# Logits from the projected self rows, turned and split on the chip, instead of from x through a folded weight

**Trace summary.** The page is one execution under the profiler, slowest core; times in us unless marked ns, Lnnn a source line. Parts: engine busy times, 40 slices in busy tenths (PEclk is TensorE's granted clock), DMA queues, the critical chain, the costliest instruction groups (busy, mean ns, idle before and its releaser), DMA issues.

```text
span 347.2 us, 6542 instructions
## 1 busy us (share of the span) xinstructions
PE 336.4 (97%) x2098; PEld 302.5 (87%) x2098; DVE 292.9 (84%) x535; ACT 132.7 (38%) x295; POOL 77.9 (22%) x115
## 2 busy tenths in 40 slices
PE   4999999999999999999999999999999999999996
PEld 3877767989998999899989998999899989998895
DVE  6876974989798989898989888988898889888782
ACT  5886446422423332333333333333333333333321
POOL 8100002112222222222222222222222222222200
PEclk9999999999999999999999999999999999999999
DMA  7997060042225322442144224422442245130201
GB/s 237 366 328 275 1 245 9 14 135 93 91 68 190 122 93 69 173 134 91 60 169 146 78 73 166 149 68 83 162 146 61 98 150 161 63 123 13 80 32 60
DMA packets 22090, 42.30 MB, mean 122 GB/s; under 512 B 4115, under 2 KB 4115, under 8 KB 22076
## 3 DMA queue, kind: packets, MB, share of 16 engines
q1 hardware_dynamic: 22076, 42.12, 35.9%
HBM read 33.53 MB, written 8.39 MB: 121 GB/s over the span
## 4 chain that ended last, share of the span: by engine, by line
PE 59%; DVE 27%; issue 5%; ACT 5%; DMA 2%; DVEq 1%; ACTq 0%; SPq 0%
PE outP L307 25%; PE lgP L307 23%; DVE cond L720 7%; PE auxP L307 4%; PE trP L493 4%; DVE m_sb L742 4%; DVE mx L749 3%; DVE w L770 3%; DVE m_sb L751 3%; PE trP L307 3%; ACT rs_junk L554 2%; ACT xh L551 2%; DVE m_sb L786 2%; DVE vb L708 1%; DMA xT_sb<-in_wqT 1%
## 5 line engine op out<-in xcount | busy, mean ns | idle before, releaser
L904 POOL TENSOR_TENSOR xl<-xT_sb,xh 128x512 fp32r<-128x512 f32 x32 | 41.3, 1291 | 234.5 <-ACT xh L551 234.5
L626 ACT ACTIVATE m_sb<-trP 128x512 f32<-128x512 f32 x32 | 19.1, 598 | 122.3 <-PE trP L493 122.3
L307 PE MATMUL lgP<-g_hi,xh 128*128 (+1 forms) x256 | 61.0, 320 | 0.4 <-DVE m_sb L742 0.3
L307 PE MATMUL lgP<-g_hi,xl 128*128 (+1 forms) x256 | 58.4, 310 | 0.0
L307 PE MATMUL lgP<-g_lo,xh 128*128 (+1 forms) x256 | 58.2, 309 | 0.0
L307 PE MATMUL outP<-ws_hi,xh 128*128 128x512 f32 x128 | 52.8, 412 | 0.0
L307 PE MATMUL outP<-ws_lo,xh 128*128 128x512 f32 x128 | 50.2, 392 | 0.0
L307 PE MATMUL outP<-ws_hi,xl 128*128 128x512 f32 x128 | 50.2, 392 | 0.0
L307 PEld LDWEIGHTS outP<-vblk,m_sb 128*128 128x128 f32 x384 | 47.7, 192 | 2.4
L617 ACT ACTIVATE m_sb<-m_sb 128x640 f32<-128x640 f32 x32 | 23.6, 739 | 63.0 <-DVE m_sb L751 35.2
L307 PE MATMUL outP<-vblk,m_sb 128*128 (+2 forms) x384 | 45.4, 268 | 0.0
(11 more groups left out here) (168 smaller groups left out, 517.7 us busy)
## 6 DMA issues: line engine op xcount, KB each, us to landing
xT_sb<-in_xT SPq DMA_DIRECT2D x32, 256.0 KB, 2.9
x_sb<-in_x SPq DMA_DIRECT2D x32, 256.0 KB, 2.8
out<-m_sb SPq DMA_DIRECT2D x32, 256.0 KB, 2.0
adj_sb<-in_adj SPq DMA_DIRECT2D x8, 880.0 KB, 4.5
xT_sb<-in_wqT SPq DMA_DIRECT2D x6, 256.0 KB, 4.7
xT_sb<-in_wselfT SPq DMA_DIRECT2D x4, 256.0 KB, 4.4
x_sb<-in_wselfT SPq DMA_DIRECT2D x4, 256.0 KB, 4.8
x_sb<-in_wkT SPq DMA_DIRECT2D x4, 256.0 KB, 3.9
```

Source lines behind the costliest of these rows:

```text
L307: return nc.tensor.matmul(o, a, b, start=start, stop=stop, skip_group_check=True)
L626: nc.scalar.activation(wT[:, 0:4 * P], trP[:, 0, :], ACT.Copy).then_inc(tr_copied, 1)
L904: nc.gpsimd.tensor_tensor(xl[:, s, :, :], xT_sb[:, s, :, :], xh[:, s, :, :].bitcast(F32), ALU.subtract).then_inc(xl_ready, 1)
```

**Old kernel.**

| | before |
|---|---|
| measured time, median of 3 | 349.04 us (348.94 to 349.59) |
| span of the profiled execution | 347.2 us |
| TensorE matmul busy | 336.4 us (97%) |
| VectorE busy | 292.9 us (84%) |
| ScalarE busy | 132.7 us (38%) |
| GpSimd busy | 77.9 us (22%) |
| DMA | 42.30 MB, mean 122 GB/s |
| chain that ended last | TensorE 59%, VectorE 27%, issue 5%, ScalarE 5%, DMA 2% |

**Task.**

```python
row_zero = v.sum(-1) == 0
q_exp = where(row_zero, 0, q[:, None, :])
self_feat = concat([v, q_exp], -1) @ W_self.T + b_self          # 4096 rows, 1024 -> 512
output = self_feat
for d in range(2):
    kv = self_feat[:, :20]
    qh = self_feat @ Wq[d].T + bq[d]                            # 16 heads of 32
    kh = kv @ Wk[d].T + bk[d]
    aff = einsum(qh, kh) / sqrt(32)
    aff = where(cond > 0, aff, -9e15) + vb                      # cond, vb: sums over the 11 labels
    w = softmax(aff)                                            # over 20 keys
    output += einsum(einsum(w, kv), Wout[d]) + bout[d]
return v + relu(output)
```

**Modification.** The folds of Wq with W_self are gone. The self rows of a tile are made first, copied out of the accumulator, turned by TensorE and split into a high and a low part; the logits are these times a G made of Wq and the keys alone. So the self rows run two tiles further ahead (four accumulators instead of two, the auxiliary ones are gone). The products of the start on 20 or 40 rows are done in plain fp32 instead of in split parts, and the constants of the logits (the part of q and of the biases) are made from G. Wq, Wk and W_out are loaded unsplit into buffers of their own.

```diff
@@ TensorE, loop
             def step(i, k):
-                following = (i, k + 1) if k + 1 < TPG else (i + 1, 0)
-                logits(*following, following[0] // GPB)
+                i1, k1 = slot_of(i, k + 1)
+                logits(i1, k1, i1 // GPB)
+                if isinstance(i, int) and i == 0 and k == 0:
+                    pe.wait_ge(crow_ready, 1)
                 turned(i, k, vb_next=True, vb_before=True)
-                self_rows(*following)
+                if isinstance(i, int) and i == 0 and k == 0:
+                    pe.wait_ge(vb01_ready, 1)
+                self_rows(*slot_of(i, k + 3), 0, KC // 2)
+                self_turned(*slot_of(i, k + 2), lgP[:, 0, :])
+                self_rows(*slot_of(i, k + 3), KC // 2, KC)
                 values(i, k, i // GPB)
+            def self_turned(i, k, sTP, early=False):
+                t = TPG * i + k
+                pe.wait_ge(snat_ready, t + 1)
+                if early:
+                    free(pe, sf_ready, t)
+                else:
+                    pe.wait_ge(masked, t)
+                for c in range(KC):
+                    last = nc.tensor.transpose(sTP[:, c * P:(c + 1) * P], s_nat[:, k % 2, c * P:(c + 1) * P], ident[:, :])
+                last.then_inc(sT_done, 1)
@@ logits
-                    for a, g in ((xh, g_hi), (xh, g_lo), (xl, g_hi)):
+                for a, g in ((sh, g_hi), (sh, g_lo), (sl, g_hi)):
@@ ScalarE, loop
+            def row_sum(i, k):
                 i2, s = slot_of(i, k)
                 act.wait_ge(x_in[s], 16 * i2 + 16)
                 free(act, rowsum_ready, TPG * i + k)
                 nc.scalar.activation(rs_junk[:, :], x_sb[:, s, :], ACT.Copy,
                                      accum_out=rowsum[:, s:s + 1]).then_inc(rowsum_ready, 1)
+            def self_out(i, k):
+                t = TPG * i + k
+                act.wait_ge(self_done, t + 1)
+                free(act, sT_done, t - 1)
+                nc.scalar.activation(s_nat[:, k % 2, :], outP[k][:, :], ACT.Copy).then_inc(snat_ready, 1)
+            def self_split(i, k, sTP):
+                t = TPG * i + k
+                act.wait_ge(sT_done, t + 1)
+                free(act, lg_done, t - 1)
+                nc.scalar.activation(sh[:, k % 2, :, :], sTP.rearrange("p (c n) -> p c n", c=KC), ACT.Copy)\
+                    .then_inc(sh_ready, 1)
+                free(act, sl_ready, t)
+                nc.scalar.activation(sf[:, :, :], sTP.rearrange("p (c n) -> p c n", c=KC), ACT.Copy)\
+                    .then_inc(sf_ready, 1)
             def turn(i, last):
                 for k in range(TPG):
                     t = TPG * i + k
+                    if not (last and k >= TPG - 2):
+                        self_out(*slot_of(i, k + 2))
+                    if not last:
+                        split_hi(i + 1, k)
+                    if not (last and k >= TPG - 3):
+                        row_sum(i, k + 3)
                     act.wait_ge(tr_done, t + 1)
                     free(act, pv_done, t)
                     nc.scalar.activation(wT[:, 0:4 * P], trP[:, 0, :], ACT.Copy).then_inc(tr_copied, 1)
...
                     if not (last and k >= TPG - 2):
                         act.wait_ge(lg_done, t + 1)
                         nc.scalar.activation(vbT[:, k % 2, :], trP[:, 1, P:2 * P], ACT.Copy).then_inc(vbT_ready, 1)
+                    if not (last and k >= TPG - 2):
+                        self_split(*slot_of(i, k + 2), lgP[:, 0, :])
                     if not (last and k >= TPG - 1):
-                        exponentials(*((i, k + 1) if k + 1 < TPG else (i + 1, 0)))
-                    if not (last and k >= TPG - 3):
-                        split_hi(i, k + 3)
+                        exponentials(*slot_of(i, k + 1))
@@ GpSimd, loop
-                    if not (last and k >= TPG - 3):
-                        split_lo(i, k + 3)
+                    if not last:
+                        split_lo(i + 1, k)
+                    if not (last and k >= TPG - 2):
+                        self_rest(*slot_of(i, k + 2))
@@ TensorE, start (the folds of Wq with W_self)
-            def fold_w(d, c):
-                n = d * KC + c
-                cs = slice(c * P, (c + 1) * P)
-                passes(foldP[n % 4], [(wq_hi[d][:, f, cs], wq_lo[d][:, f, cs], w1_hi[:, f, :], w1_lo[:, f, :])
-                                      for f in range(KC)]).then_inc(m_done, 1)
```

More of the change, by code:

```diff
@@ L62, with build @@
 NCOLS = C_BB + 1
-def build(nc, x, xT, x20, adj, wselfT, w1, wqT, wkT, woT, cols, bout, out):
+def build(nc, x, xT, x20T, adj, wselfT, wq, wkT, woT, cols, bout, out):
     G = x.shape[0]
@@ L111, in build @@
         bout_sb = sb("bout_sb", [B + 1, ND, F])
[L112 to L124, removed]
+        m_flat = wq_sb[:, :, :].rearrange("p a b -> p (a b)")
         rep_f = m_flat[:, 0:HM]
@@ L193, in build @@
         LABELS = (0, 3, 9, L)
[L197 to L217, removed]
+        folds = [(c, ic) for c in range(KC) for ic in range(KC)]
+        CK = 4 * DM
         def slot_of(i, k):
@@ L226, in free @@
                 eng.wait_ge(s, n)
-        folds = [(ic, c) for ic in (0, KC, *range(1, KC)) for c in range(KC)]
-        MIDDLE = 7
-        vb01P = trP[:, 0, 256:256 + 2 * P]
+        vb01P = outP[3][:, 0:2 * P]
         block = ctx.enter_context(nc.Block())
@@ L249, in _ @@
-            sp.wait_ge(part_lo, len(pieces))
+            sp.dma_start(vcq[:, 0:KC, 0:N20], x20T).then_inc(x20_in, 16)
+            sp.dma_start(cols_sb[:, :], cols).then_inc(cols_in, 16)
+            for n in range(KC):
+                sp.dma_start(wraw[:, n, :], wselfT[n * P:(n + 1) * P, :]).then_inc(ws_in[n], 16)
+            sp.dma_start(xT_sb[:, 0, :, :], xT[0, 0]).then_inc(xT_in[0], 16)
+            for n in range(KC, 2 * KC):
+                sp.dma_start(wraw[:, n, :], wselfT[n * P:(n + 1) * P, :]).then_inc(ws_in[n], 16)
@@ new lines, in _ @@
+            for n in range(ND * KC):
+                sp.dma_start(wk_sb[:, n, :], wkT[n // KC, n % KC * P:(n % KC + 1) * P, :]).then_inc(wk_in[n], 16)
+                if n == 1:
+                    sp.dma_start(xT_sb[:, 1, :, :], xT[0, 1]).then_inc(xT_in[1], 16)
+            sp.wait_ge(rep_ready, 2)
+            for n in range(ND * KC):
+                sp.dma_start(wq_sb[:, n, :], wq[n // KC, n % KC * P:(n % KC + 1) * P, :]).then_inc(wq_in, 16)
+            sp.dma_start(xT_sb[:, 2, :, :], xT[0, 2]).then_inc(xT_in[2], 16)
@@ new lines, in _ @@
+            sp.dma_start(adj_sb[:, :, :, :], adj[0]).then_inc(adj_in, 16)
+            for k in range(2):
+                sp.dma_start(x_sb[:, k, :], x[0, k]).then_inc(x_in[k], 16)
+            sp.wait_ge(bout_zeroed, 1)
+            sp.dma_start(bout_sb[B:B + 1, :, :], bout).then_inc(bout_in, 16)
+            sp.wait_ge(s20_done, 1)
+            sp.wait_ge(ws_hi_ready, KC)
+            sp.wait_ge(ws_lo_ready, KC)
+            for n in range(ND * KC):
+                sp.dma_start(wraw[:, n, :], woT[n // KC, n % KC * P:(n % KC + 1) * P, :]).then_inc(wo_in[n // KC], 16)
@@ L250, in _ @@
+            sp.dma_start(xT_sb[:, 3, :, :], xT[0, 3]).then_inc(xT_in[3], 16)
+            for k in range(2, TPG):
+                sp.dma_start(x_sb[:, k, :], x[0, k]).then_inc(x_in[k], 16)
             for k in range(TPG):
-                sp.dma_start(xT_sb[:, k, :, :], xT[0, k]).then_inc(xT_in[k], 16)
-                sp.dma_start(x_sb[:, k, :], x[0, k]).then_inc(x_in[k], 16)
+                sp.wait_ge(xl_ready, k + 1)
+                sp.dma_start(xT_sb[:, k, :, :], xT[1, k]).then_inc(xT_in[k], 16)
@@ L254, in _ @@
+            sp.wait_ge(gc_copied, KC)
+            sp.dma_start(gcl[:, :, :], gc6[B + 1:2 * (B + 1), :, :]).then_inc(gcl_in, 16)
             sp.wait_ge(vblk_zeroed, 1)
[L255 to L269, removed]
             for d in range(ND):
@@ L277, in _, with turn @@
                             .then_inc(vblk_in, 16)
+                if d == 0:
+                    sp.wait_ge(gc_ready, 3)
+                    for r, part in enumerate((gc_hi, gc_lo)):
+                        for b in range(B):
+                            sp.dma_start(rep[VB_Z + r:VB_Z + r + 1, b, :].bitcast(F32), part[b:b + 1, b, :].bitcast(F32))\
+                                .then_inc(rep_in, 16)
+                        sp.dma_start(rep[VB_Z + 2 + r:VB_Z + 3 + r, :, :].bitcast(F32), part[B:B + 1, :, :].bitcast(F32))\
+                            .then_inc(rep_in, 16)
+            sp.wait_ge(crow_ready, 2)
+            for b in range(B):
+                sp.dma_start(vblk[Z_ROW:Z_ROW + 1, b, :], crow[b:b + 1, :]).then_inc(vblk_in, 16)
+                sp.dma_start(vblk[Z_ROW + 1:Z_ROW + 2, b, :], crow[B:B + 1, :]).then_inc(vblk_in, 16)
             sp.wait_ge(adj_used, 1)
             sp.dma_start(adj_sb[:, :, :, :], adj[1]).then_inc(adj_in, 16)
-            def turn(i, more, more_adj):
+            def turn(i, more, more_xT, more_adj):
                 for k in range(TPG):
-                    if more:
```

(190 more changed lines are left out.)

350 lines of the change are left out of this document (97 added, 253 removed).

**Estimate beforehand.** The prediction took TensorE to bound the loop, VectorE following closely, and after the change a full round of waits per tile. It added 45 to 50 us over 28 tiles, less 9, for about 384 us, range 361 to 396.

**Outcome.** Change in run time: +17.9%.

| | before | after |
|---|---|---|
| measured time, median | 348.99 us | 412.53 us |
| ratio to before (95% interval) | 1 | 1.1786 (1.1738 to 1.1834) |
| span of the profiled execution | 347.2 us | 410.3 us |
| first turn of the weights at | 74.86 us | 87.34 us |
| a tile, first to 29th turn (28 steps) | 8.73 us | 10.47 us |

The change loses in each part of the run. Of the 63.1 us that the span grows, the loop has 48.8 (28 x 1.74), the start 12.5 and the end 1.8. The 29th turn of the kernel before began at 319.18 us in its chain of waits. TensorE is busy 87% of the span (97% before), VectorE 67% (84%): TensorE's busy time grew by 20 us, VectorE's fell by 16, so most of what was added is waiting. Some executions of a kernel are over 1.5% slower than its fastest, at a lower granted clock; the ratio and the times of the experiments leave them out (after: 410.63, 412.08 and 412.98 us).

What follows compares the result with a forecast made beforehand.

Steps and rivals of the forecast that it cites:

- Each tile waits for a full round: Loop: finish, x load, row sum, copies, split, exponentials, sums, next finish take 10.3 to 10.5 us against 8.7, over 28 tiles.
- The wide cap reduction hides inside the wait for the load: Loop, VectorE: the wide cap reduction was to fit inside the wait for the load; no separate size given.
- By work alone the loop would go to 9.0 us a tile, near 350 us: Loop: TensorE gains four 128-column turns, 0.44 us a tile; by work alone 9.0 us a tile, near 350 us in all.
- I credit 6 us: Start: two weight folds go, small products run in full fp32, a longer chain of row copies comes; 6 us saved.
- 2 to 3 us at the end: End of the kernel: 2 to 3 us saved, since no self rows are left to do there.

**Why the prediction was wrong.**

The prediction said 384 us (361 to 396); measured were 412.53. The direction was right, and the total of the loop, by luck; the start and the end were not. The terms as written add up to 385 to 390 (349, plus 45 to 50 for the loop, less 9 for the start and the end), so that 384 itself is a slip of some us.

**The main cause of the slowdown is the loop, which went from 8.73 to 10.47 us a tile, 48.8 us in all (45 to 50 were forecast). It has four parts.** First the granted clock, 7 us: it was 0.96 in the last four groups of the changed kernel's profiled execution, and in a kernel with the same loop, and one load of the start moved, it stayed at 1.00 and the loop took 10.23 us a tile. Then the order on ScalarE, 0.48 x 28 = 13 us: with the row sum put back behind the exponentials the loop takes 9.75, also at 1.00. Then the shared bank, 0.54 x 28 = 15 us: with the self rows besides turned into another bank, which needs no wait for VectorE's cap of the logits, the loop takes 9.21. The rest to 8.73 is 0.48 x 28 = 13 us, with TensorE busy 39.85 of 40 us, so it is TensorE's own work; the four added turns alone are 0.44 of the 0.48. The part of the clock rests on one profiled execution of each kernel. The shares hold for this order of undoing: put alone into the kernel before, the order of the row sum costs 24 us.

**"Each tile waits for a full round": right as a mechanism, wrong in what it governs.** The round goes from a finish through the load of x that it releases, the row sum, the copies, the split, the exponentials and the sums to the next finish. I forecast 10.3 to 10.5 us for it and multiplied by 28. Where the chain of waits runs through it, it measures 9.71 us (most of the miss is from the sums to the finish, 2.3 us and not 2.8), and it does so in 8 of 28 tiles. A round is a floor for each tile, to be set against that tile and not against the mean. In the kernel before, four tiles in turn take 11.29, 6.76, 9.47 and 7.44 us from finish to finish; with the row sum moved ahead and nothing else, 11.28, 9.14, 9.46 and 9.24: only the short tiles grow, up to the round. That the mean of 10.47 met the forecast is luck: it is made up of long tiles, tiles at the round, the wait for a bank and the lower clock.

**"The wide cap reduction hides inside the wait for the load": wrong.** VectorE's reduction comes after the finish that starts the round, and the tile that holds it is longer than the round in any case (11.29 us in the kernel before). It delays the cap of the next logits (201.89 us against a finish at 196.89). In the changed kernel TensorE's turn of the self rows waits for that cap, because it overwrites the bank that the cap reads. That tile took 10.64 us. I had priced the turns by their work alone.

**"By work alone the loop would go to 9.0 us a tile, near 350 us": the first half nearly right, the second not.** The prediction's own 8.7 and 0.44 make 9.1. With both causes of waiting gone, the early row sum and the shared bank, the loop is at 9.21, but the kernel with both gone and with an earlier start still takes 1.0596 times the time before, about 370 us.

**"I credit 6 us" for the start: this is the term that took the forecast out of its range.** The first turn came 12.5 us later than before (87.34 against 74.86), an error of 18.5 us; without it the time would have been 394, inside the range. Of the 18.5 us, 10.0 are shown by a run, and the rest is argued or open.

SyncE issues its loads in order. A load for the second group, which waits for a split at 64 us, stood ahead of the small copies of the constants, ready at 53.5. With that one load moved behind them the first turn came at 77.32 us, 10.0 earlier. The prediction named the row copies, but gave them no time and no wait in the queue.

The other 8.5 us stay open. One candidate is that the full fp32 products of the start ran at a slow pace. From the kernel after, chain of waits (start, us, what):

```profile
5.63 13.85 PE trP L272 x64
19.49 4.76 PE outP L272 x12
24.25 3.50 PE trP L272 x32
...
31.71 2.88 PE outP L272 x12
```

The first 64 products, of 42 columns, take 0.216 us each; the 32 at 24.25, of 40 columns, 0.109. The first twelve of 512 columns take 4.76 us, the next twelve 2.88. Against the later pace that is 6.9 + 1.9 = 8.8 us (64 x 0.107; 4.76 - 2.88). The prediction has no term for this pace. No run undid it, so that the 8.8 us lie on the path is argued from the chain and not shown by a run. The other candidate is the small copies themselves: with the one load moved, the chain still ran through their issue on SyncE from 55.99 to 71.64 us, 0.57 to 0.88 us each, and no run undid that either.

**"2 to 3 us at the end": wrong by 4 to 5.** From the 29th turn of the weights to the end it took 29.8 us against 28.0, not 2 to 3 less. The twelve products of the last tile's values alone took 2.77 us, where other tiles take 1.42; the mean granted clock from 378 us on is 0.87. No run undid this.

**What to carry to other kernels.**

On an engine that works in order, an instruction that waits for a load passes its wait to all behind it. Ask of each place what released the load: if it is a finish that itself waits for something behind the instruction, a round is closed. Here one instruction's place cost 13 us in the changed kernel and 24 in the one before. Set the sum of the round against each tile and not against the mean: it is a floor, which lengthens the short tiles and leaves the long ones, so that the short ones can no longer make up for them. Where a matmul writes into a bank that another engine still reads, its wait counts as well as its work. And before a difference of two loops is put down to an edit, look at the granted clock of both: here it was 7 of 20 us.

**What the runs showed of the hardware.**

**TensorE's pace at the start.** In the start of the kernel after, neighbouring matmuls of 512 columns stand 0.43 us apart, or 1.2 columns a nanosecond, the pace of the lower of TensorE's two levels (1.2 and 2.4 GHz), and 0.23 us apart from 23.6 us on (timeline: start, us, line, operation):

```profile
20.28 0.63 PE L272 MATMUL outP<-ws_hi,xl 128*128 128x512 f32 x1
20.71 0.63 PE L272 MATMUL outP<-ws_hi,xh 128*128 128x512 f32 x1
...
23.63 0.39 PE L272 MATMUL outP<-ws_lo,xh 128*128 128x512 f32 x1
23.86 0.39 PE L272 MATMUL outP<-ws_hi,xl 128*128 128x512 f32 x1
```

Before that, TensorE did 13.85 us of products of 42 columns, and the matmuls behind them still went at the slow pace. No run varied what went before, so what kept it slow is not shown. The column of the granted clock stands at 1.00 in that stretch, so it did not show this. It does show the later fall, 0.60 between 72 and 84 us, a stretch in which TensorE's 11.32 us wait for the constant rows ended (window, length, busy times by engine, granted clock, DMA share, GB/s):

```profile
72.00:84.00 12.00, 6.45 (x18) 4.92 (x19) 9.04 (x15) 2.46 (x5) 1.93 (x3) 0.60 0.13 19
```

The Trainium skill, "TensorE: Matmul & The Clock Gate", section "What's actually happening", says that the array's clock is gated to 1.2 GHz by default, and that activity releases it to 2.4. The two spacings, 0.43 and 0.23 us for 512 columns, and the fall after the wait agree with that.

**VectorE beside GpSimd.** VectorE's edge sums (L645, 128x160, two inputs in SBUF) take 0.385 us as a median, before and after. Before, none takes over 0.387 us, and none runs beside a GpSimd instruction. After, ten of the 80 take 1.01 to 1.46 us, and each of the ten runs beside a 128x512 pass of GpSimd: seven beside the split of x, which now stands at another place of the loop, and three beside the new pass over the self rows, as here (start, us, engine, line; GpSimd is POOL):

```profile
223.56 1.87 DVE L645 SCALAR_TENSOR_TENSOR vb<-adj_sb,cols_sb,vb 128x160 f32<-128x160 int32 x2
...
223.98 1.27 POOL L846 TENSOR_TENSOR sl<-sf,sh 128x512 fp32r<-128x512 f32 x1 [5.36 <-ACT sf L514]
```

Two such sums take 1.87 us instead of about 0.8, and the second ends about when the GpSimd pass does. Over the span their mean is 0.478 us against 0.383, 80 x 0.095 = 7.6 us of VectorE's time. The Trainium skill, "GPSIMD Engine Reference", section "Specifications", says that GpSimd's way into SBUF is shared with VectorE, with contention for VectorE instructions that have two SBUF inputs; the trace agrees with 1.46 us against 0.385. What it costs the whole was not tried by itself.
